# Products with the identity in the waits of TensorE, in a fused image-and-text transformer layer

## The chip, the cores and the metric

The kernel runs on one core of a Trainium2 chip. The metric is the device time of one execution in microseconds (us), here the median of several runs. TensorE (PE) does matrix products and transposes, VectorE (DVE), ScalarE (ACT) and GpSimd (POOL) the elementwise work, SyncE (SP) issues most of the transfers.

## The reference

Eight samples, each of 64 image tokens and 77 text tokens (141 tokens, 1128 in all), of 256 values, go through one layer in float32:

```python
h = patches(x) @ Wp.T + b + pos           # 16x16 patches, 768 values each
h = concatenate([h, txt], axis=1)
n = layernorm(h)
q = softplus(gelu(n @ q_w1.T + q_b1) @ q_w2.T + q_b2); k likewise
v = gelu(n @ v_w.T + v_b);  g = gelu(n @ g_w.T + g_b)
z = 1 / (einsum('bhcn,bhc->bhn', q, k.sum(-1)) * SCALE + 256)
A = einsum('bhcn,bhcm->bhnm', q, k)       # 16 x 16 per head
o = (einsum('bhnm,bhdm->bhdn', A, v) * SCALE + v) * z[:, :, None, :]
h = h + (o.reshape(...) * g) @ p_w.T + p_b
n = layernorm(h)
w = softmax of the top 2 of 8 experts of n @ Wg
h = h + sum over the 2 experts of w * ((silu(n @ W1) * (n @ W2)) @ W3)
      + (silu(n @ Ws1) * (n @ Ws2)) @ Ws3
```

## The kernel before

Every engine has one program, written out by hand in order; an engine works through its own instructions and waits on semaphores (`pe.wait_ge(sem, n)`) for the others. Nothing reorders the program of an engine, so work behind a wait is late with it. PSUM is one tensor `ps` of 8 banks of 512 float32 columns; `C` is 256, `P` is 128, `TI` is 4 (tiles of image tokens), `TF` is 9 (tiles of all tokens), `B` is 8.

TensorE's program goes through these stages:

1. **Image.** It transposes the patch weights `wpn` (line 1191, 12 transposes), then the image in three pairs of blocks `xrs` (line 1203, 8 transposes a pair). Ahead of each pair it waits for the copy of a colour plane that makes the patches contiguous: two of them are made by VectorE (line 791, semaphore `xr_d`), one by ScalarE (line 573, `xr_a`), each from a transfer. VectorE copies the first four blocks out of PSUM (line 795), after its two plane copies in program order, and ScalarE the last two (line 576). Then come the patch products (line 1240, 6 f32 products of 256 columns for each of 4 tiles), mixed with the transposes of the other weights (line 1212) and of the normed tokens (line 1230). VectorE takes each tile of patch products (line 838), adds positions and norms it.
2. **Layers of q, k, v, g** (lines 1274 and 1284).
3. **Attention**, in 4 pairs of samples: grams (lines 1304, 1305), sums (line 1313), `spread` of the inverses (line 1321, f32 products with the identity as the moving operand), the mixed values (lines 1334, 1337). VectorE multiplies with g, SyncE writes the result to `mix_dram` and loads it back by token rows as `xs` (line 372).
4. **Output projection.** `mix_turn(k)` transposes the `xs` rows of a group of two tiles (line 1349), waiting for each tile's load; ScalarE copies them; `project(k)` multiplies with the projection weights (line 1364); VectorE adds to the residual and takes the second norm; `turn2` transposes the normed rows (line 1374). For the last groups, `TI - 2`, `TI - 1` and `TI`, nothing else is left for TensorE in between.
5. **Shared expert, up** (line 1429), with the routing between its pieces on VectorE. GpSimd scatters the token rows into the slots of the experts (line 549), ScalarE and VectorE split the expert weights in a high and a low part.
6. **Shared expert, down**, for 7 tiles (line 1498), while the scatters end. Then TensorE waits for the first slot rows `sl_x`, which SyncE loads after the last scatter.
7. **25 slots of 128 token rows**: `x_turn` (line 1479) transposes the slot's rows, `up` (line 1514, 12 products), `h_turn` (line 1522), `down` (line 1532, 9 products), always with the next slot's `up` between a slot's `h_turn` and `down`. The last two shared tiles, the load of the scattered results and the final sum follow.

An f32 product counts as two TensorE instructions in the profile, a transpose as one.

Of the kernel before, what the change touches and what calls it, by code (L numbers as in the profile page):

```python
# [12 lines left out]
P = 128  # L13
# [6 lines left out]
C = 256  # L20
# [15 lines left out]
TI = B // 2  # L36
# [11 lines left out]
def rows_of(i):  # L48
    return P if i < TF - 1 else LAST


def fused_layer(nc, x, txt, Wp, tok_b, q_w1, q_b1, q_w2, q_b2, k_w1, k_b1, k_w2, k_b2, v_w, v_b,
# [11 lines left out]
    with ExitStack() as ctx:  # L64
        at = [-(-nc.sbuf_base // 32) * 32]

        def place(name, shape, dt=F32, where=None):

            size = 4
            for n in shape[1:]:  # L70
                size *= n
            size = -(-size // 32) * 32
            off = at[0] if where is None else where[0]
            t = nc.alloc_sbuf_tensor_at(name, shape, dt, offset=off)
            if where is None:
                at[0] += size
            else:
                where[0] += size
                assert where[0] <= where[1], (name, where)
            return t  # L80
# [127 lines left out]
        ident = place("ident", [P, P])  # L208
# [34 lines left out]
        ps = ctx.enter_context(nc.psum_tensor("ps", [P, 8, 512], F32))  # L243
# [102 lines left out]
        def hidden(m):  # L346

            return min(P, HS - m * P), slice(m * P, (m + 1) * P)
# [834 lines left out]
        def _(pe):  # L1183
            pe.wait_ge(k_ready, CONSTS)

            pe.wait_ge(ld_wp, 16)
            for f in range(3):
                for kt in (2 * f, 2 * f + 1):
# [6 lines left out]

            for q, f in enumerate(XORDER):
                if q % 2 == 0:
                    pe.wait_ge(*((xr_d, 1), (xr_d, 2), (xr_a, 1))[q // 2])
                if q >= 4:
                    pe.wait_ge(x_c, q - 3)  # L1200
                for w in range(4):
                    c0 = ((f % 2) * 4 + w) * P
                    ins = pe.transpose(ps[:, 4 + q % 4, w * P:(w + 1) * P], xrs[:, f // 2, c0:c0 + P], ident[:, :])
                ins.then_inc(x_t, 1)
# [33 lines left out]
            for i in range(TI):  # L1238
                for kt in range(KP):
                    ins = pe.matmul(ps[:, i, 0:C], patchT[:, kt, i * P:(i + 1) * P], wpT[:, kt, :],  # L1240
                                    start=(kt == 0), stop=(kt == KP - 1))
# [96 lines left out]
                                    mm3[:, b % 2, cs], start=True, stop=True)  # L1338
                ins.then_inc(at_o, 1)

            def mix_turn(k):

                for a, i in enumerate(GROUPS[k]):
                    n = rows_of(i)
                    pe.wait_ge(ld_xs[i], 16)
                    if k >= 1:
                        pe.wait_ge(xs_c, k)
                    for c in range(KC):
                        ins = pe.transpose(ps[:, 6, a * C + c * P:a * C + c * P + n], xs[0:n, i % XS, c * P:(c + 1) * P], ident[0:n, 0:n])
                    if n < P:  # L1350

                        for c in range(KC):
                            ins = pe.transpose(ps[:, 6, c * P + n:(c + 1) * P], xs[0:P - n, i % XS, c * P:(c + 1) * P],
                                               ident[0:P - n, 0:P - n])
                ins.then_inc(xs_t, 1)

            def project(k):
                pe.wait_ge(xs_c, k + 1)
                if k >= 1:
                    pe.wait_ge(h2_r, GROUPS[k][0])  # L1360
                for a, i in enumerate(GROUPS[k]):
                    n = rows_of(i)
                    for c in range(KC):
                        ins = pe.matmul(ps[0:n, 7, a * C:(a + 1) * C], xsT[:, a, c * P:c * P + n], pwT[:, c, :],  # L1364
                                        start=(c == 0), stop=(c == KC - 1))
                ins.then_inc(y_p, 1)

            def turn2(i):
                n = rows_of(i)
                pe.wait_ge(n2, i + 1)  # L1370
                if i >= 2:
                    pe.wait_ge(n2_l, i - 1)
                for c in range(KC):
                    ins = pe.transpose(ps[:, TURN2[i % 2], c * P:c * P + n], xn2[0:n, i, c * P:(c + 1) * P], ident[0:n, 0:n])
                ins.then_inc(n2_t, 1)
# [19 lines left out]
            for gp in range(TI):  # L1395
                more = gp + 1 < TI
                v = 3 * gp + 3
                gram(2 * gp)
                gram(2 * gp + 1)
                if more:  # L1400
                    layer2(v)
                    layer2(v + 1)
                sums(2 * gp)
                sums(2 * gp + 1)
                if more:
                    layer2(v + 2)
                if gp >= 1 and more:
                    mix_turn(gp - 1)
                spread(2 * gp)
                spread(2 * gp + 1)  # L1410
                if gp >= 1 and more:
                    project(gp - 1)
                mixed(2 * gp)
                mixed(2 * gp + 1)
# [17 lines left out]

            pe.wait_ge(sp_y, 3 * TI)
            mix_turn(TI - 2)
            project(TI - 2)
            mix_turn(TI - 1)
            turn2(0)
            turn2(1)
            project(TI - 1)
# [28 lines left out]
            for t in range(TF):  # L1468
                n = rows_of(t)
                ins = pe.matmul(ps[:, 4, RANKS + (t + 1) * E:RANKS + (TF + 1) * E], ones[0:n, :],  # L1470
                                both[0:n, t, :].unsqueeze(1).broadcast_to([n, TF - t, E]),
                                start=False, stop=(t == TF - 1), skip_group_check=True)
# [3 lines left out]
            def x_turn(s, j, i):  # L1476
                pe.wait_ge(sl_ld[j], 16 * (i + 1))
                for k in range(KC):
                    ins = pe.transpose(ps[:, 4 * j + k, 384:512], sl_x[:, j, k * P:(k + 1) * P], ident[:, :])  # L1479
                ins.then_inc(sl_tx, 1)  # L1480
# [8 lines left out]
            def shared_down(i, k0=0, k1=KS):  # L1489
                n = rows_of(i)  # L1490
                c, c0 = i * P // SW, i * P % SW
                if k0 == 0:
                    pe.wait_ge(s_h, CHUNK_DONE[c])
                    if i >= 4:
                        pe.wait_ge(s_o, i - 3)
                for k in range(k0, k1):
                    r = hidden(k)[0]
                    ins = pe.matmul(ps[0:n, DOWN[i % 4], 0:C], hsT[0:r, c, k, c0:c0 + n], ws3[0:r, k, :],  # L1498
                                    start=(k == 0), stop=(k == KS - 1))
                if k1 == KS:  # L1500
                    ins.then_inc(s_dn, 1)

            for i in range(BEFORE_SLOTS):
                shared_down(i)
            x_turn(0, 0, 0)


# [97 lines left out]
```

## Time and profile before

| | us |
|---|---|
| median of 3 runs | 328.11 (327.42 to 329.26) |
| the profiled execution | 327.57 |
| its span, first to last instruction | 325.8 |
| TensorE busy | 281.1 (86% of the span) |
| VectorE busy | 170.9 (52%) |
| ScalarE busy | 133.9 (41%) |
| GpSimd busy | 82.6 (25%) |
| PE share of the chain that ended last | 64% |
| transfers' share of it | 14% |

All durations in the text come from the profiled execution. The granted clock is the share of TensorE's full 2.4 GHz that the chip let it have: 1.00 is 2.4 GHz, 0.50 is 1.2 GHz; its mean over the span is 0.951. The chain that ended last is followed back from the last instruction, at each step to what released it. In a timeline, the number in brackets is the idle time of the engine ahead of the row and what ended it. A row of several instructions ends with the latency of the last, so the next row on the engine can begin before its end.

### The profile page before, as it was taken

How to read it: one execution, taken by the hardware profiler on the slowest of the kernel's cores; microseconds unless marked ns; L12 is line 12 of the kernel's file. 1: busy time of each engine (PE TensorE's matmuls, PEld its weight loads, DVE VectorE, ACT ScalarE, POOL GpSimd, SP SyncE). 2: the span in 40 equal slices, each digit the busy share in tenths (PEclk: the TensorE clock that was granted, in tenths of full speed). 3: DMA queues.
4: the chain of work that ended last, by engine and by line, in shares of the span. 5: the costliest groups of instructions: out<-in, count | busy, mean ns of one | idle time of the engine just before them, and what ended most of it. 6: DMA issues, size and time to landing. Idle time of an engine off the chain costs nothing.

```text
span 325.8 us, 5461 instructions
## 1 busy us (share of the span) xinstructions
PE 281.1 (86%) x1731; PEld 255.1 (78%) x1732; DVE 170.9 (52%) x403; ACT 133.9 (41%) x250; POOL 82.6 (25%) x99
## 2 busy tenths in 40 slices
PE   2269999999889989499979999589999999999950
PEld 2158899998687866389969977379999999999920
DVE  0157766586657663884484379432433343434226
ACT  2023465596451703442743294023443444344300
POOL 9405100036000200000740688401322232223210
PEclk9999999999999987699999999958999999999995
DMA  5983129949232563590000122331222122210048
GB/s 180 215 242 147 38 73 352 394 168 344 51 53 27 156 115 42 145 267 0 0 2 1 70 97 74 82 39 50 76 81 66 54 66 74 75 57 26 2 149 277
DMA packets 46217, 36.09 MB, mean 111 GB/s; under 512 B 24661, under 2 KB 41782, under 8 KB 46183
## 3 DMA queue, kind: packets, MB, share of 16 engines
q1 hardware_dynamic: 41855, 24.45, 27.3%
q0 software_dynamic: 3280, 8.78, 8.1%
q10 hardware_dynamic: 1064, 2.62, 2.6%
q8 instruction: 11, 0.18, 0.2%
q14 instruction: 7, 0.06, 0.1%
HBM read 25.02 MB, written 12.42 MB: 115 GB/s over the span
## 4 chain that ended last, share of the span: by engine, by line
PE 64%; DMA 14%; POOL 6%; DVE 6%; issue 5%; ACT 2%; SPq 1%; ACTq 1%; POOLq 0%; DVEq 0%
PE ps L1514 16%; PE ps L1532 8%; PE ps L1429 8%; POOL slot_dram L549 6%; PE ps L1274 6%; PE ps L1284 5%; DMA xst<-in_x_dram 5%; DMA mix_dram<-ogt 4%; PE ps L1240 4%; PE ps L1522 3%; DMA xs<-mix_dram 2%; PE ps L1364 2%; PE ps L1479 2%; DVE hb L1170 2%; PE ps L1334 1%
## 5 line engine op out<-in xcount | busy, mean ns | idle before, releaser
L557 POOL DMA_INDIRECT y_dram<-sl_y,idx x25 | 24.6, 986 | 79.0 <-ACT sl_y L755 79.0
L1514 PE MATMUL ps<-w12h,sl_xTh 128*128 x100 | 35.8, 358 | 0.2 <-issue 0.2
L1144 DVE TENSOR_TENSOR sl_hTl<-ps,sl_hTh 128x384 fp32r<-128x384 f32 x25 | 13.9, 558 | 37.8 <-ACT sl_hTh L749 37.8
L1514 PE MATMUL ps<-w12l,sl_xTh 128*128 x100 | 33.6, 336 | 0.0
L1514 PE MATMUL ps<-w12h,sl_xTl 128*128 x100 | 33.5, 335 | 0.0
L755 ACT ACTIVATE sl_y<-ps,gate 128x256 f32<-128x256 f32 x25 | 11.9, 475 | 42.4 <-PE ps L1532 42.4
L549 POOL DMA_INDIRECT slot_dram<-xn,posu x18 | 22.2, 1233 | 19.5 <-issue 19.5
L1498 PE MATMUL ps<-ws,hsT 128*128 128x256 f32 (+3 forms) x108 | 26.9, 394 | 0.0
L1429 PE MATMUL ps<-x2Th,ws12h 128*128 128x384 f32 (+1 forms) x72 | 24.7, 344 | 2.2 <-DVE hsT L1015 2.2
L1498 PEld LDWEIGHTS ps<-ws,hsT 128*128 128x128 f32 (+3 forms) x108 | 18.7, 186 | 7.3 <-issue 5.3
L1429 PE MATMUL ps<-x2Th,ws12l 128*128 128x384 f32 (+1 forms) x72 | 24.1, 335 | 0.0
L1429 PE MATMUL ps<-x2Tl,ws12h 128*128 128x384 f32 (+1 forms) x72 | 24.1, 334 | 0.0
L1149 DVE TENSOR_TENSOR sl_h<-sl_s,ps 128x352 f32<-128x352 f32 x25 | 13.0, 522 | 20.0 <-PE ps L1514 20.0
L1532 PE MATMUL ps<-w3h,sl_hTh 128*128 x75 | 21.0, 280 | 0.0
L1532 PE MATMUL ps<-w3l,sl_hTh 128*128 x75 | 21.0, 279 | 0.0
L1532 PE MATMUL ps<-w3h,sl_hTl 128*128 x75 | 21.0, 279 | 0.0
L539 POOL TENSOR_TENSOR w12l<-w,w12h 128x1408 fp32r<-128x1408 f32 x3 | 9.6, 3239 | 44.4 <-ACT w12h L685 44.4
L1514 PEld LDWEIGHTS ps<-w12h,sl_xTh 128*128 128x128 f32 x100 | 20.0, 200 | 0.6 <-issue 0.6
L1514 PEld LDWEIGHTS ps<-w12l,sl_xTh 128*128 128x128 f32 x100 | 20.0, 200 | 0.0
L1514 PEld LDWEIGHTS ps<-w12h,sl_xTl 128*128 128x128 f32 x100 | 19.8, 198 | 0.0
L681 ACT ACTIVATE sil<-ps 128x384 f32<-128x384 f32 (+3 forms) x18 | 8.7, 484 | 22.1 <-PE ps L1429 22.1
L1015 DVE TENSOR_TENSOR hsT<-sil,ps 128x384 f32<-128x384 f32 (+3 forms) x18 | 9.8, 544 | 15.2 <-ACT sil L681 15.0
(232 smaller groups left out, 721.6 us busy)
## 6 DMA issues: line engine op xcount, KB each, us to landing
w<-in_L_ffn_W_dram SPq DMA_DIRECT2D x16, 352.0 KB, 7.7
slot_dram<-empty POOLq DMA_DIRECT2D x1, 3250.0 KB, 12.9
sl_x<-slot_dram SPq DMA_DIRECT2D x25, 128.0 KB, 2.0
w<-in_L_ffn_W_dram SPq DMA_DIRECT2D x8, 256.0 KB, 4.4
ws<-in_L_ffn_Ws_dram SPq DMA_DIRECT2D x2, 704.0 KB, 5.2
hb<-h_dram SPq DMA_DIRECT2D x1, 1024.0 KB
xs<-mix_dram SPq DMA_DIRECT2D x8, 128.0 KB, 2.0
yb<-y_dram SPq DMA_DIRECT2D x4, 256.0 KB, 5.1
```

Of the source, the lines that this page charges most:

```text
L549: pool.indirect_dma_start(out=slot_dram, out_offset=bass.IndirectOffsetOnAxis(ap=posu[0:n, j, i:i + 1], axis=0), in_=xn2[0:n, i, :], in_of ...
L557: pool.indirect_dma_start(out=y_dram, out_offset=bass.IndirectOffsetOnAxis(ap=idx[:, s:s + 1], axis=0), in_=sl_y[:, s % 2, :], in_offset=N ...
L755: act.activation(sl_y[:, j, :], ps[:, 4 * j + 3, 0:C], ACT.Copy, scale=gate[:, bass.ds(s, 1)]).then_inc(sl_yr, 1)
L1144: dve.tensor_tensor(sl_hTl[:, j, :], ps[:, 4 * j + 2, 0:KH * P], sl_hTh[:, j, :], ALU.subtract).then_inc(sl_hl, 1)
L1149: dve.tensor_tensor(sl_h[:, j, :], sl_s[:, j, :], ps[:, 4 * j + 1, 0:H], ALU.mult).then_inc(sl_hr, 1)
L1240: ins = pe.matmul(ps[:, i, 0:C], patchT[:, kt, i * P:(i + 1) * P], wpT[:, kt, :], start=(kt == 0), stop=(kt == KP - 1))
L1274: ins = pe.matmul(ps[:, 4 + n % 4, 0:CW], lhs, rhs, start=(k + a == 0), stop=(k == KC - 1 and a == 2))
L1284: ins = pe.matmul(out, lhs[:, c128], rhs, start=(k + a == 0), stop=(k == KC - 1 and a == 2))
L1429: ins = pe.matmul(ps[:, PAIR[v % 2] + n, 0:rows_in(cs)], lhs[:, n, k, ms], rhs[:, k, cs], start=(k + a == 0), stop=(k == KC - 1 and a == 2))
L1498: ins = pe.matmul(ps[0:n, DOWN[i % 4], 0:C], hsT[0:r, c, k, c0:c0 + n], ws3[0:r, k, :], start=(k == 0), stop=(k == KS - 1))
L1514: ins = pe.matmul(ps[:, 4 * j + n, 0:H], x[:, j, k * P:(k + 1) * P], w[:, at12], start=(k == 0 and w is w12hf and x is sl_xTh), stop=(k == ...
L1532: ins = pe.matmul(ps[:, 4 * j + 3, 0:C], h[:, j, k * P:(k + 1) * P], w[:, at3], start=(k == 0 and w is w3hf and h is sl_hTh), stop=(k == K ...
```

## The change

A helper `spin(n, bank)` multiplies the identity by itself `n` times, a 128x128 f32 product, into columns 256 to 383 of a PSUM bank that nobody reads there. It is called on TensorE: 16, 12 and 12 times ahead of the waits for the three image pairs; 5 times between the transposes and the projection of group `TI - 2`; 18 times behind that projection; 14 times between the two tiles of group `TI - 1`; and 24 times between the shared down-products and the first slot's transposes. Nothing is removed or moved.

```diff
@@ tensor program
+            def spin(n, bank):
+
+                for _ in range(n):
+                    pe.matmul(ps[:, bank, C:C + P], ident[:, :], ident[:, :], start=True, stop=True)
+
...
             for q, f in enumerate(XORDER):
                 if q % 2 == 0:
+                    spin((16, 12, 12)[q // 2], TI - 1)
                     pe.wait_ge(*((xr_d, 1), (xr_d, 2), (xr_a, 1))[q // 2])
...
-            def mix_turn(k):
+            def mix_turn(k, spins=0):
 
                 for a, i in enumerate(GROUPS[k]):
                     n = rows_of(i)
+                    if a:
+                        spin(spins, 5)
                     pe.wait_ge(ld_xs[i], 16)
...
             pe.wait_ge(sp_y, 3 * TI)
             mix_turn(TI - 2)
+            spin(5, 5)
             project(TI - 2)
-            mix_turn(TI - 1)
+            spin(18, 5)
+            mix_turn(TI - 1, 14)
             turn2(0)
             turn2(1)
             project(TI - 1)
...
             for i in range(BEFORE_SLOTS):
                 shared_down(i)
+            spin(24, 3)
             x_turn(0, 0, 0)
```

## Rows read from the trace of the kernel before

**Rows 1.** The page: TensorE's granted clock in 40 slices of the span, in tenths.
```profile
PEclk9999999999999987699999999958999999999995
```

**Rows 2.** Chain of waits, image stage: start us, us, what.
```profile
20.40 1.97 PE ps L1203 x8
...
23.11 7.54 PE ps L1240 x24
30.64 1.75 PE ps L1212 x16
32.39 2.59 PE ps L1240 x12
```

**Rows 3.** Timeline of TensorE, first bursts: start us, us, what; in brackets the idle time before.
```profile
5.75 2.80 PE L1191 MATMUL ps<-ident,wpn 128*128 128x128 f32 x12 [5.75 <-DMA wpn<-in_L_tok_Wp_dram]
11.63 1.97 PE L1203 MATMUL ps<-ident,xrs 128*128 128x128 f32 x8 [3.09 <-DVE xrs L791]
```

**Rows 4.** Timeline of VectorE, image stage.
```profile
15.69 0.69 DVE L791 COPY xrs<-xst 128x1024 f32<-128x1024 f32 x1 [4.12 <-DMA xst<-in_x_dram]
...
28.09 0.20 DVE L809 RECIPROCAL rs<-rs 128x8 f32<-128x8 f32 x1 [1.47 <-ACT rs L580]
...
35.02 0.42 DVE L838 TENSOR_TENSOR hI<-ps,posb 128x256 f32<-128x256 f32 x1 [0.72 <-PE ps L1240]
...
39.02 0.42 DVE L838 TENSOR_TENSOR hI<-ps,posb 128x256 f32<-128x256 f32 x1 [0.96 <-PE ps L1240]
```

**Rows 5.** Windows: PE, PEld, DVE, ACT, POOL busy; clock, DMA share, GB/s.
```profile
119.60:126.38 6.78, 5.78 (x23) 4.84 (x24) 2.25 (x9) 0.00 (x0) 0.00 (x0) 0.50 0.34 56
126.38:133.20 6.82, 3.43 (x20) 2.47 (x19) 3.62 (x15) 3.79 (x5) 0.00 (x0) 1.00 0.52 62
133.20:140.00 6.80, 4.83 (x15) 3.66 (x16) 5.61 (x9) 2.49 (x4) 0.00 (x0) 0.50 0.70 207
211.70:221.90 10.20, 8.99 (x31) 7.77 (x32) 3.06 (x11) 2.51 (x6) 0.00 (x0) 0.50 0.32 47
```

**Rows 6.** Chain of waits, attention and last projections.
```profile
110.80 0.89 PE ps L1321 x8
...
121.61 2.07 PE ps L1321 x8
```

**Rows 7.** Timeline of TensorE, last projections.
```profile
127.11 0.60 PE L1349 MATMUL ps<-ident,xs 128*128 128x128 f32 x4
128.40 1.99 PE L1364 MATMUL ps<-pwT,xsT 128*128 128x256 f32 x8 [0.69 <-ACT xsT L623]
133.09 0.61 PE L1349 MATMUL ps<-ident,xs 128*128 128x128 f32 x2 [2.70 <-DMA xs<-mix_dram]
135.68 0.69 PE L1349 MATMUL ps<-ident,xs 128*128 128x128 f32 x2 [1.97 <-DMA xs<-mix_dram]
...
137.05 3.45 PE L1364 MATMUL ps<-pwT,xsT 128*128 128x256 f32 x8
140.34 0.60 PE L1374 MATMUL ps<-ident,xn 128*128 128x128 f32 x4
```

**Rows 8.** Timeline of TensorE, end of shared products and first slots.
```profile
205.72 2.08 PE L1498 MATMUL ps<-ws,hsT 128*128 128x256 f32 x8
211.59 0.61 PE L1479 MATMUL ps<-ident,sl_x 128*128 128x128 f32 x2 [3.79 <-DMA sl_x<-slot_dram]
212.58 0.66 PE L1479 MATMUL ps<-ident,sl_x 128*128 128x128 f32 x2 [0.37 <-DMA sl_x<-slot_dram]
213.40 0.66 PE L1514 MATMUL ps<-w12h,sl_xTh 128*128 x1 [0.16 <-issue]
...
217.96 0.90 PE L1522 MATMUL ps<-ident,sl_h 128*128 128x128 f32 x3 [0.68 <-DVE sl_h L1149]
...
222.32 0.28 PE L1532 MATMUL ps<-w3h,sl_hTh 128*128 x1
```

**Rows 9.** Chain of waits, up-products of a slot at the high clock.
```profile
224.08 1.94 PE ps L1514 x12
```

## The prediction, made before the changed kernel was run

> **What bounds the kernel now.** I read the granted clock over the whole span first, because the change only adds TensorE work and can pay only through the clock. The page's slices show it high nearly everywhere, with a dent at slices 15 to 17 and one at 27 and 28 [rows 1]. The windows put numbers on it: 0.50, which is the 1.2 GHz level, from 119.6 to 126.4 us, again from 133.2 to 140.0, and from 211.7 to 221.9; between them it is 1.00, the 2.4 GHz level [rows 5]. The printed clock is 1.00 from the start, but the durations say otherwise: 8 image transposes take 1.97 us at 20.40, while 16 weight transposes of the same shape take 1.75 us at 30.64, 0.109 us each; and 24 patch products take 7.54 us where 12 later ones take 2.59, 0.216 us each [rows 2]. So TensorE is slow until inside those 24: 7.54 - 24 x 0.216 = 2.36 us are lost, which at double time is about 11 products or 4.7 us, and the rise is at about 27.8. I then read the chain of waits to see which slow stretches lie on the path. The third image burst, the patch products and the slow attention work are PE pieces of it [rows 2, 6]; the projections and first slots are too, with transfers in front of them for which TensorE waits 2.70, 1.97 and 3.79 us [rows 7, 8].
>
> **What lets the clock rise.** It rose after 4.7 us of unbroken work from 23.11, after 4.8 us from 121.61, and 4.3 us after 135.68 [rows 2, 5, 6, 7]. At the slots, work starts at 213.40 but breaks for 0.68 us at 217.3, and the rise comes at 221.9, 8.5 us after the start [rows 5, 8]. It fell after a stretch with 2.70 us of idle (130.4 to 133.1) and after one with 3.79 us (207.8 to 211.6) [rows 5, 7, 8]. So filling waits with real products should hold it.
>
> **Price of one spin.** No row is identity times identity. The nearest is line 1321, an f32 product with the identity as its moving operand and the same 128x128 output: 4 products (8 instructions, since an f32 product is two) take 0.89 us at the high clock and 2.07 at the low [rows 6]. I take 0.2225 us high. Doubled this is 0.445 low; the row itself gives 0.52, and both are kept.
>
> **Image transposes: +16, +12, +12 spins.** They are queued in TensorE ahead of the wait for the image, so the whole TensorE queue stands behind them. The first 16 start when the weight transposes end, at 8.55, in a wait of 3.09 us [rows 3]. With a rise 4.7 us later, at 13.25, 10.6 spins run at 0.445 and 5.4 at 0.2225 (1.2 us): they end at 14.45 instead of the 11.63 at which the transposes could begin. That costs nothing yet, since DVE would copy the first patches only after its second image copy, which ends at 16.38 [rows 4]. Then 8 transposes x 0.109 = 0.87, 12 spins = 2.67, 0.87, 2.67: the third burst begins at 21.54 instead of 20.40 [rows 2], is done with its latency at 22.57 instead of 22.37, and the ACT copy behind it (0.74 us as before) lets the patch products start at 23.3 instead of 23.11. They take 24 x 0.216 = 5.18 instead of 7.54 and end at 28.5 instead of 30.65: **2.15 us** won on TensorE. Bounds: a rise only after all 16 spins gives 15.67, or 16.85 at 0.52 each, and a gain of 0.9 down to a loss of 0.25; an early rise gives up to 3.3.
> What is late next is DVE. From 28.09, where its run begins after a chain from the text load that the change doesn't touch, to its last copy of the patch products at 39.02 it idles only 0.72 + 0.96 us, both times for TensorE [rows 4]. Its work can start no earlier, so the gain there is cut to **1.7 us**. Everything until the attention follows on PE, DVE and ACT in turn and moves with it as one; I see no transfer there that would keep its own time.
> A rule of the Trainium skill bears on where the rise comes. The bursts of transposes at 5.75 and 11.63 did not raise the clock, since the one at 20.40 is slow too [rows 2, 3], but each is too short to decide. "TensorE: Matmul & The Clock Gate", Part 4, states that transposes do not count as activity for the gate. If they counted, the first 12 (from 5.75) would bring the rise to 5.75 + 4.7 = 10.45 and the first spins would end at 13.05; by the rule it is 14.45. Both give 1.7 us in the sum, because DVE cuts the gain.
>
> **Attention.** Nothing is added there, and the fall at 119.6 has its cause in that stage. I leave it at 0.
>
> **Projections: +5, +18, +14 spins.** The 4 transposes of mix_turn(TI - 2) issue until 127.55; 5 spins (1.11) stand where ACT's copy made a wait of 0.69 [rows 7], so the projection begins at 128.65, issues for 1.73 and ends at 130.4. 18 spins (4.0) last until 134.4; the rows of xs for it were there at 133.1 [rows 7]. Two transposes, then 14 spins (3.1) until 137.7, where the last rows of xs were there at 135.68: **2.0 us late**. Behind these spins stand the transpose, turn2, the projection, and through DVE and ACT the second norm. From there the path runs at the high clock: transposes 0.2, copy and latencies some 0.9, projection at 138.8, 8 x 0.216 = 1.73, end of issue at 140.5. Before, the projection began at 137.05 and the next transposes at 140.34 [rows 7]. So the stage wins 3.3 - 1.75 = 1.55 us in the projection, 0.3 in the transposes and loses 2.0: **+0.1 us**, nothing. Bounds: -0.5 if the spins are a little shorter, and +3.7 as below.
>
> **Slots: +24 spins.** TensorE issues its last shared product until 207.6 (8 x 0.216 after 205.72, with a little loss) and is then idle, 3.79 us by the row behind it [rows 8]. 24 x 0.2225 = 5.34 end at 212.95, so the first transposes are 1.35 us late (before: 211.59). The second pair, before at 212.58, now follows at once. From the first pair to the first up-products it took 213.40 - 211.59 = 1.81 us through ACT and DVE; some 0.3 of it was slow TensorE, so they start at 212.95 + 1.5 = 214.4, 1.0 us late. Then the clock is high: from here to the first down-products it took 222.32 - 213.40 = 8.92 us; at the high clock it is 12 products in 1.94 [rows 9] and 0.2 of latency, the 0.68 of idle time for DVE, 5 transposes x 0.109 = 0.55, and 12 products again 1.94, in all 5.3. They start at 219.7 instead of 222.32: **2.6 us** won. The slots after it follow on TensorE, products on products [rows 9], so nothing takes it back. The load of the third slot waits for the first transposes and moves with them, 1.35 us; its own transposes come 4.8 us after those, and nothing before showed them waiting (they follow the work of 217.96 directly), so I cost it at nothing. Bounds: if the clock still falls, the stage loses the 1.0; if the up-products had to wait for nothing but the spins, it wins 3.0.
>
> **Sum.** The profiled run took 327.57 us around a span of 325.8. 327.57 - 1.7 + 0.1 - 2.6 = 323.4. The median of the runs before is 328.11, 0.54 above the profiled one, so on that scale I forecast **323.9 us**, 1.3% less.
>
> **Rivals.**
> (a) The fall at 119.6 moves away. The low stretch follows half-array products and small idle times, and the work arrives 1.7 us earlier in the span; should the clock hold, the stage wins what 6.8 us at the low clock cost, 1.18 us in the row of line 1321 alone (2.07 against 0.89) and by the share of busy time about 2.5 in all: 321.4 [rows 5, 6]. For it: 3 runs before spread over 1.8 us, so something of this kind differs from run to run. Against it: the cause itself is untouched. "TensorE: Matmul & The Clock Gate", Part 1, states that the number of slow matmuls of one kernel differs between executions. Chance 0.10.
> (b) The clock rises later after 121.6, and the projections' spins run slow, back to back, where idle time was. Each us of low clock after 127.1 then costs half a us, as all of it is TensorE work. A rise some 3 us later (129.5; the slots' rise took 8.5 us from 213.4) costs 5 spins 1.1, the 8 products 1.7 and 0.9 ahead of them, less 0.4 already counted: +3.3, 327.2. Chance 0.17.
> (c) **Slower**: the identity, nearly all zeros, does not count as work, so spins run at the low clock and hold nothing. At the images 16 spins end at 15.67, each burst takes 1.74 and each 12 spins 5.34: the third burst ends at 31.8 instead of 22.4, 9.4 us late, the products still start slow, and the slots lose 1.0 more: some 338 at the least. It decides at the first 16 spins: unless the clock rises by about 18 us the images lose. Against it: line 1321, with the identity streaming, was 2.07 of the 4.8 us ahead of the rise at 126.4 [rows 5, 6]. A milder form is (b) with a rise after 136, where 8.4 us of low clock eat the whole gain. Chance 0.09 in all.
> (d) The spins do as meant, but DVE or the transfers take back most of the image gain and the slot spins end later than 213: a gain under 0.5%, about 327. Chance 0.07.
>
> **How the numbers follow.** Forecast 0.57 with its own 322 to 326; (a) 0.10, (b) 0.17, (c) 0.09, (d) 0.07. 0.5%, about what a measurement of this kernel can tell from no change, is 1.64 us, that is below 326.5. Forecast and (a) are faster, with a part of (b): 0.74. Same: 0.17. Slower: 0.09. The range leaves out (c) and a little of the far ends: 321.0 to 328.0.
>
> **What would show it.** The patch products of line 1240: 24 in 5.2 us, from about 23.3. DVE without idle time between 28 and 39. The clock at 1.00 from 126.4 to the end, with no low stretch at 133 to 140 and none at 212 to 222. The last transpose of the second-last group at about 137.7 - 1.7 = 136 in the new span. First down-products 2.6 us earlier relative to the end of the shared products. The forecast is wrong if the first 16 spins don't end by 15.5, or if a low stretch covers any of the 37 spins.

## The result, and the profile after

| | before | after |
|---|---|---|
| median of 14 runs | 328.79 us (327.33 to 329.75) | 326.72 us (324.10 to 329.66) |
| the profiled execution, its span | 327.57, 325.8 | 328.11, 326.1 |

The ratio is 0.9926, 95% interval 0.9903 to 0.9949: 2.1 us less on the medians, about half of the forecast. The ratio leaves out two executions of the changed kernel, 329.03 and 329.66 us, as too far above its fastest; the medians have them. The changed kernel spreads over 5.6 us, and its profiled execution lies 1.4 us above its median, 0.5 above the profiled one of before; so I read each stage by its own length, and the stages that decide over several profiles. The low clock at the slots is gone from the page (slices 27 and 28 in [rows 1]), the dent at 15 and 16 stays, and there is a new one at slice 6:

```profile
PEclk9999979999999986999999999999999999999995
```

The chain of waits of the changed kernel (start us, us, what) begins not with the image but with the load of the text, and the layers of q and k (line 1280, before 1274) start at 41.36, as before at 41.39. The first 18 instructions of that line take 4.89 us; before it was 3.34, the last row here, from the chain of the kernel before.

```profile
3.10 21.82 DMA tx<-in_txt_dram
...
41.36 4.89 PE ps L1280 x18
...
47.12 15.48 PE ps L1280 x90
```

```profile
41.39 3.34 PE ps L1274 x18
```

TensorE's timeline shows the image stage as forecast. The spins are over by 13.3; the patch products take 5.42 us instead of 7.54 [rows 2]. Behind them stands a new wait of 1.06 us for a weight load:

```profile
5.70 2.80 PE L1196 MATMUL ps<-ident,wpn 128*128 128x128 f32 x12 [5.70 <-DMA wpn<-in_L_tok_Wp_dram]
8.30 5.17 PE L1189 MATMUL ps<-ident 128*128 128x128 f32 x32
...
14.18 2.84 PE L1189 MATMUL ps<-ident 128*128 128x128 f32 x24
...
21.16 1.09 PE L1209 MATMUL ps<-ident,xrs 128*128 128x128 f32 x8 [0.26 <-ACT xrs L573]
23.04 5.42 PE L1246 MATMUL ps<-wpT,patchT 128*128 128x256 f32 x24 [0.79 <-issue]
29.51 1.97 PE L1218 MATMUL ps<-ident,wnat 128*128 128x128 f32 x16 [1.06 <-DMA wnat<-in_L_attn_p_w_dram]
```

The windows (columns as in [rows 5]) show the clock. Idle time in front of line 1280 is followed by a **new low stretch from 42.0 to 45.4**: of the 3.4 us ahead of it TensorE works 1.64. In the kernel before it works 2.06 us of the same window (the last row here is that kernel's), and no low stretch follows. The one behind the grams is there as before; the spins of the projections and slots hold the clock high:

```profile
38.60:42.00 3.40, 1.64 (x14) 1.28 (x13) 3.23 (x13) 1.64 (x4) 0.00 (x0) 1.00 0.19 45
42.00:45.40 3.40, 3.40 (x13) 3.40 (x12) 1.02 (x4) 2.23 (x3) 0.00 (x0) 0.50 0.02 5
120.70:127.60 6.90, 6.35 (x26) 5.09 (x27) 2.04 (x8) 0.00 (x0) 0.00 (x0) 0.52 0.27 50
130.40:138.60 8.20, 8.20 (x72) 8.10 (x71) 5.71 (x17) 3.19 (x4) 0.00 (x0) 1.00 0.62 132
209.40:215.00 5.60, 5.60 (x51) 5.60 (x51) 0.54 (x2) 0.00 (x0) 0.18 (x1) 1.00 0.58 75
```

```profile
38.60:42.00 3.40, 2.06 (x17) 1.72 (x16) 2.68 (x11) 1.53 (x4) 0.00 (x0) 1.00 0.16 39
```

At the projections TensorE reaches the last xs transposes at 138.56 and line 1437 (before: 1429) at 144.41. From the last line 1327 (before: 1321) this is 22.14 us, where before it was 142.73 - 121.61 = 21.12 ([rows 6]; the last row here is the kernel before):

```profile
122.27 2.07 PE L1327 MATMUL ps<-ident,zr 128*128 128x128 f32 x8 [0.46 <-DVE zr L903]
...
131.20 4.18 PE L1189 MATMUL ps<-ident 128*128 128x128 f32 x36
135.22 0.38 PE L1357 MATMUL ps<-ident,xs 128*128 128x128 f32 x2
...
138.56 0.38 PE L1357 MATMUL ps<-ident,xs 128*128 128x128 f32 x2
...
143.12 1.08 PE L1372 MATMUL ps<-pwT,xsT 128*104 128x256 f32 x4 [0.65 <-DVE hb L932]
144.41 0.41 PE L1437 MATMUL ps<-x2Th,ws12h 128*128 128x384 f32 x1 [0.21 <-DVE x2Tl L994]
```

```profile
142.73 0.41 PE L1429 MATMUL ps<-x2Th,ws12h 128*128 128x384 f32 x1
```

VectorE's timeline tells what was late next: the split of the shared weights (line 924) stands in its queue ahead of the residual add (line 932), for which TensorE waits 0.65 us at 143.12:

```profile
140.56 1.75 DVE L924 TENSOR_TENSOR ws12l<-ws,ws12h 128x1536 fp32r<-128x1536 f32 x1
142.22 0.75 DVE L932 TENSOR_TENSOR hb<-ps,hb 128x256 f32<-128x256 f32 x2
```

At the slots the spins end at 214.9, and the first down-products start at 221.84, 12.37 us after the last shared product ended (209.47 in the chain). Before it was 222.32 - 207.80 = 14.52 [rows 8]:

```profile
209.40 5.62 PE L1189 MATMUL ps<-ident 128*128 128x128 f32 x48
214.86 0.60 PE L1489 MATMUL ps<-ident,sl_x 128*128 128x128 f32 x4
216.43 0.42 PE L1525 MATMUL ps<-w12h,sl_xTh 128*128 x1 [0.97 <-DVE sl_xTl L1111]
...
221.84 0.28 PE L1543 MATMUL ps<-w3h,sl_hTh 128*128 x1
```

### The profile page after: what moved, and what is told of

It reads as the page before. It is cut to its first block, busy times and chain, and to the rows that moved or that the text cites. A ratio compares the mean times of both kernels' runs of the same rounds, so it can differ in the third digit from the quotient of the medians.

```text
span 326.1 us, 5865 instructions
## 1 busy us (share of the span) xinstructions
PE 295.9 (91%) x1933; PEld 272.4 (84%) x1934; DVE 170.0 (52%) x403; ACT 133.9 (41%) x250; POOL 82.2 (25%) x99
## 3 DMA queue, kind: packets, MB, share of 16 engines
HBM read 25.02 MB, written 12.42 MB: 115 GB/s over the span
## 4 chain that ended last, share of the span: by engine, by line
PE 72%; DMA 11%; DVE 9%; ACT 3%; issue 2%; SPq 1%; POOLq 0%; DVEq 0%; ACTq 0%
PE ps L1525 15%; PE ps L1437 11%; PE ps L1543 8%; PE ps L1508 7%; DMA tx<-in_txt_dram 7%; PE ps L1280 6%; PE ps L1290 6%; PE ps L1189 4%; PE ps L1533 3%; DMA yb<-y_dram 2%; PE ps L1489 2%; PE ps L1311 2%; PE ps L1310 2%; PE ps L1372 1%; PE ps L1340 1%
## 5 line engine op out<-in xcount | busy, mean ns | idle before, releaser
L1525 PE MATMUL ps<-w12h,sl_xTh 128*128 x100 | 34.3, 343 | 1.0 <-DVE sl_xTl L1111 1.0
L1525 PE MATMUL ps<-w12l,sl_xTh 128*128 x100 | 32.4, 324 | 0.0
L1525 PE MATMUL ps<-w12h,sl_xTl 128*128 x100 | 32.3, 323 | 0.0
L755 ACT ACTIVATE sl_y<-ps,gate 128x256 f32<-128x256 f32 x25 | 11.9, 475 | 41.9 <-PE ps L1543 41.9
L1189 PE MATMUL ps<-ident 128*128 128x128 f32 x202 | 25.2, 285 | 0.0
L1189 PEld LDWEIGHTS ps<-ident 128*128 128x128 f32 x202 | 24.7, 202 | 0.4 <-issue 0.3
L1437 PE MATMUL ps<-x2Th,ws12l 128*128 128x384 f32 (+1 forms) x72 | 24.1, 335 | 0.0
L1437 PE MATMUL ps<-x2Tl,ws12h 128*128 128x384 f32 (+1 forms) x72 | 24.1, 335 | 0.0
L539 POOL TENSOR_TENSOR w12l<-w,w12h 128x1408 fp32r<-128x1408 f32 x3 | 9.6, 3239 | 45.4 <-ACT w12h L685 45.4
L1525 PEld LDWEIGHTS ps<-w12h,sl_xTh 128*128 128x128 f32 x100 | 18.9, 189 | 1.2 <-issue 1.2
L1525 PEld LDWEIGHTS ps<-w12l,sl_xTh 128*128 128x128 f32 x100 | 18.8, 188 | 0.0
L1525 PEld LDWEIGHTS ps<-w12h,sl_xTl 128*128 128x128 f32 x100 | 18.8, 188 | 0.0
```

Source lines behind the costliest of these rows:

```text
L755: act.activation(sl_y[:, j, :], ps[:, 4 * j + 3, 0:C], ACT.Copy, scale=gate[:, bass.ds(s, 1)]).then_inc(sl_yr, 1)
L1189: pe.matmul(ps[:, bank, C:C + P], ident[:, :], ident[:, :], start=True, stop=True)
L1437: ins = pe.matmul(ps[:, PAIR[v % 2] + n, 0:rows_in(cs)], lhs[:, n, k, ms], rhs[:, k, cs], start=(k + a == 0), stop=(k == KC - 1 and a == 2))
L1525: ins = pe.matmul(ps[:, 4 * j + n, 0:H], x[:, j, k * P:(k + 1) * P], w[:, at12], start=(k == 0 and w is w12hf and x is sl_xTh), stop=(k == ...
```

## The experiments

Every kernel is the kernel before with the parts named; e7, e9, e13, e14, e15 and e16 are e4 (image spins and hold) with the edit shown, e12 is e1 with it. Lengths are read from the profile of each: **L** is the start of the layers (line 1274 or its like), **proj** the time from the last `spread` (line 1321) to the first shared up-product (line 1429), **slots** from the end of the shared products to the first down-products. Each length comes from one profile. Kernels with one run stand beside a run of before from their own chip, which for e16 took 333.61 us, so their times say little.

| kernel | median (runs) | ratio, 95% | text used | L | proj | slots |
|---|---|---|---|---|---|---|
| before | 328.79 (14) | | 23.06 | 41.39 | 21.12 | 14.52 |
| after | 326.72 (14) | 0.9926 (0.9903 to 0.9949) | 25.02 | 41.36 | 22.14 | 12.37 |
| e1 image | 327.52 (12) | 0.9967 (0.9931 to 1.0003) | 24.75 | 41.09 | 21.07 | 14.53 |
| e2 projections | 327.54 (12) | 1.0000 (0.9969 to 1.0031) | 23.72 | 41.55 | 21.96 | 12.81 |
| e3 slots | 327.34 (12) | 0.9962 (0.9931 to 0.9993) | 23.94 | 43.14 | 21.20 | 12.38 |
| e4 image, hold | 327.11 (12) | 0.9962 (0.9933 to 0.9991) | 24.70 | 41.04 | 21.15 | 14.57 |
| e5 all, shorter | 325.55 (6) | 0.9871 (0.9821 to 0.9921) | 24.10 | 40.44 | 20.18 | 10.91 |
| e6 projections, shorter | 328.49 (1) | | 23.81 | 42.50 | 20.01 | 12.86 |
| e7 text | 326.70 (10) | 0.9952 (0.9920 to 0.9984) | 24.86 | 41.20 | 21.43 | 14.72 |
| e8 attention | 328.77 (1) | | 23.74 | 43.09 | 20.73 | 12.86 |
| e9 wide | 326.71 (10) | 0.9947 (0.9909 to 0.9985) | 23.52 | 39.85 | 21.18 | 14.70 |
| e15 wide again | 326.90 (1) | | 23.13 | 39.48 | 21.02 | 14.57 |
| e16 loop | 324.38 (1) | | 23.58 | 39.91 | 20.55 | 12.84 |
| e12 one column | 334.43 (1) | | 24.07 | 48.69 | 21.50 | 14.62 |
| e13 wide, one column | 334.02 (1) | | 25.96 | 45.41 | 20.94 | 14.65 |
| e14 the same, 14 and 14 | 336.73 (1) | | 26.76 | 48.32 | 21.16 | 14.64 |
| e10 all, wide, routing | 322.59 (6) | 0.9851 (0.9802 to 0.9900) | 23.26 | 39.59 | 20.28 | 11.02 |
| e11 all, narrow, routing | 321.61 (6) | 0.9823 (0.9785 to 0.9860) | 25.70 | 42.03 | 20.04 | 10.92 |
| e18 = e11 again | 322.44 (6) | 0.9829 (0.9781 to 0.9876) | 25.34 | 41.68 | 19.93 | 10.96 |
| e17 = e11 with loops | 322.71 (6) | 0.9802 (0.9750 to 0.9855) | 23.93 | 40.64 | 20.11 | 10.99 |

**One part at a time.** e1 keeps the image spins, e2 those of the projections, e3 those of the slots:

```diff
 e1 e2 e3
 +   -   -    spin((16, 12, 12)[q // 2], TI - 1)
 -   +   -    spin(5, 5) / spin(18, 5) / mix_turn(TI - 1, 14)
 -   -   +    spin(24, 3)
```

> Only the image spins (16, 12, 12); the projections and the slots as before. Theory: TensorE's own gain of about 2.1 us on the patch products (24 instructions in 5.4 instead of 7.54 us) is there, but the layers of q and k can't start before VectorE and the text load allow it, so line 1280 starts at 41 us +-1 as before and the median is within 1 us of before (ratio 0.997 to 1.003). Rival (the prediction): the gain of 1.7 us arrives, line 1280 starts near 39.7 us, ratio 0.995.

> Only the spins around the last projections (5, 18, 14). Theory: they end about 2 us behind the rows of xs they wait beside, and the high clock doesn't pay that back because VectorE's own order (split of the shared weights, line 924, ahead of the residual add, line 932) is moved with them: +0.9 us, ratio 1.003. Rival (the prediction): +0.1 us, ratio 1.000. A third: a low clock covers the spins in part of the runs, up to +3 us and a wide spread.

> Only the 24 spins ahead of the slots. Both the theory and the prediction: no low clock behind the shared products, the way from their end to the first down-products 2.2 to 2.6 us shorter, ratio 0.992 to 0.993; so this part alone would be the whole gain measured for the change. Rival: the shorter way is lost in the loop and the final loads, ratio over 0.996.

The three ratios multiply to 0.993, that of the change: as far as the intervals tell (0.003 and more each way), its parts neither help nor hinder one another. e1: 0.9967 lies between theory and prediction and its interval holds both; its profile is the theory's (L at 41.09). But "as before" rests on one profile of before. In the five profiles without image spins (before, e2, e3, e6, e8) L is 41.39 to 43.14, 42.3 on average; in e3 and e8 the clock rises later and the patch products take 8.29 and 8.33 us. In the seven with narrow image spins it is 40.44 to 42.03, 41.3 on average. So the image spins bring the layers about 1 us forward, which is e1's 1.1 us. The new low stretch is in it too:

```profile
41.70:44.60 2.90, 2.90 (x11) 2.90 (x11) 0.79 (x3) 1.37 (x2) 0.00 (x0) 0.50 0.02 6
```

e2 takes nothing off. Its chain of waits shows VectorE behind the 28 spin instructions, first the split, then the residual add, and 21.96 us for the stage:

```profile
121.38 2.07 PE ps L1326 x8
...
134.52 3.13 PE ps L1189 x28
...
139.56 1.66 DVE ws12l L924
141.23 0.68 DVE hb L932 x2
...
143.34 2.35 PE ps L1436 x12
```

The theory's +0.9 us is in the stage (0.84), but not in the median, whose interval, up to 1.0031, doesn't exclude it; there was no low clock over the spins.

e3: the stage takes 12.38 us, as in the changed kernel (12.37), but its 0.9962 is only half of the 0.992 to 0.993 expected: 1.2 us. One reason can be seen in the table. Without these spins the stage takes 14.5 to 14.7 us in nine profiles, but 12.8 to 12.9 in four (e2, e6, e8, e16): there the clock rises by itself over 3 us earlier, and the spins could win only 0.5 us. The profile of before is one of the nine. How often its other executions have the early rise isn't shown, but their mean clocks speak for seldom: with the late rise the mean is 0.951, as in its profile, and 3.4 us less of low clock would make it 0.956. Of its 83 executions on record beside the experiments 44 have 0.950 to 0.952 and one has 0.957 (an early rise with one more low stretch elsewhere would hide in the 44).

The rival is not excluded either: from the first down-products to the end of the span it takes 104.02 us in e3 and 103.48 in before, and over all profiles 103.6 to 104.3 with slot spins (seven), 103.4 to 104.2 without (thirteen), 0.2 more with them on average. Where e3's other 1 us went stays open.

The slot spins' timeline in e3:

```profile
210.13 5.63 PE L1189 MATMUL ps<-ident 128*128 128x128 f32 x48
215.59 0.60 PE L1486 MATMUL ps<-ident,sl_x 128*128 128x128 f32 x4
```

**Holding the clock ahead of the layers (e4).**

```diff
+            pe.wait_ge(w_l, 4)
+            spin(5, 5)
             pe.wait_ge(pads, 6)
             for n, (c, w, m) in enumerate(P1):
```

> The image spins and 5 more spins into bank 5 right ahead of line 1280, where TensorE waits 1.2 us for VectorE. Theory: the changed kernel's fall of the clock at 42.0 us, which costs 1.5 us, comes from idle time and transposes ahead of line 1280; with the spins there it is gone, and the time is up to 1.5 us below the kernel with image spins alone where that has the fall. Rival: the fall was due to something else or rare, and the two kernels have the same time.

The low stretch at 42 is gone (windows of e4), and the first 18 instructions of the layers take 3.35 us instead of e1's 4.90. So it takes the idle time there to bring it about; alone it isn't enough, since before has 1.34 us of it at the same place and no fall. In e4's profile the clock falls once more at 89.0, in the attention, and the median is only 0.4 us under e1's, not more than the scatter: the idle-time theory stands, its price in the median does not show.

```profile
40.00:42.00 2.00, 1.95 (x15) 1.76 (x14) 1.90 (x9) 0.48 (x2) 0.00 (x0) 1.00 0.30 74
42.00:44.00 2.00, 2.00 (x13) 2.00 (x13) 0.44 (x2) 1.57 (x2) 0.00 (x0) 1.00 0.00 0
```

**Spins that end with the wait (e5, e6).** e5 has all of the change with 3, 12 and 10 spins at the projections, 17 ahead of the slots, and the hold. e6 has only the projections' part of that.

```diff
-            spin(5, 5)
+            spin(3, 5)
...
-            spin(18, 5)
-            mix_turn(TI - 1, 14)
+            spin(12, 5)
+            mix_turn(TI - 1, 10)
...
-            spin(24, 3)
+            spin(17, 3)
```

> All the spins of the change but fewer where they ended late: 3, 12 and 10 instead of 5, 18 and 14 at the projections, 17 instead of 24 ahead of the slots, and the 5 spins ahead of line 1280. Theory: the image stage stays where the text load and VectorE put it, the projections win some 1.5 us against the changed kernel, the slots start 1.5 us earlier: some 3 us under the changed kernel's median of 326.7, ratio to before 0.984 to 0.989. Rival: spins that end before the wait does let the clock fall again, and the time is that of the changed kernel or above.

> Only the projections' spins, 3, 12 and 10. Theory: the loss of 0.9 us from the last line 1321 to the first line 1429 (22.0 us against 21.1 before) came from spins ending 2 us late; it turns into a gain of 0.5 to 1 us (20.1 to 20.6). Rival: VectorE's queue alone sets it, whatever the number of spins: 21 to 22 us.

As the theory had it. In e6 the projections' stage takes 20.01 us (122 to 137 us of TensorE's timeline), 1.95 less than with the longer spins and 1.1 less than before. e6 is one profile, but the table bears it out: 19.9 to 20.3 us in the six with the shorter spins, 20.5 to 21.5 in the twelve without any. The last transposes now start at 137.18, right when xs is there:

```profile
123.07 2.07 PE L1326 MATMUL ps<-ident,zr 128*128 128x128 f32 x8 [0.46 <-DVE zr L903]
...
134.62 0.44 PE L1356 MATMUL ps<-ident,xs 128*128 128x128 f32 x2 [0.22 <-DMA xs<-mix_dram]
...
137.18 0.44 PE L1356 MATMUL ps<-ident,xs 128*128 128x128 f32 x2
```

In e5 the slots' stage takes 10.91, another 1.46 us less. Here too the spins end where the transfer lands:

```profile
209.51 4.06 PE L1189 MATMUL ps<-ident 128*128 128x128 f32 x34
213.45 0.44 PE L1491 MATMUL ps<-ident,sl_x 128*128 128x128 f32 x2
...
215.08 0.42 PE L1527 MATMUL ps<-w12h,sl_xTh 128*128 x1 [0.55 <-DVE sl_xTl L1111]
```

e5's ratio, 0.9871, is within what was expected; its median is 1.2 us under the changed kernel's, not 3. Its windows show what takes from it: a low stretch of about 10 us behind the wait of the routing (2.24 us, line 1439), which neither before nor after had in their profiles (e6 has one of 3 us at the same place):

```profile
166.80:176.60 9.80, 9.80 (x40) 9.80 (x39) 2.23 (x10) 1.78 (x3) 0.00 (x0) 0.50 0.00 0
```

Its cost can be read: from the first shared up-product to the end of the shared products it takes 69.81 us in e5 and 66.60 in e6, and 65.05 to 65.08 in all the other profiles. Most of e5's executions seem to have it: one has a mean clock of 0.971 and took 321.92 us, the other five 0.956 to 0.965 and 324.9 to 327.4 us.

**The text load (e7).** SyncE holds the third of the seven weight loads back until the last colour plane of the image has landed:

```diff
             for n, w in enumerate((q_w1, k_w1, v_w, g_w, q_w2, k_w2, p_w)):
+                if n == 2:
+                    sp_.wait_ge(ld_x[1], 32)
```

> The kernel with image spins and the hold, and SyncE waits for the last colour plane ahead of the third of seven weight loads, so that the text load has fewer transfers beside it. Theory: with image spins the text's landing sets when line 1280 starts, 16.3 us later (24.7 and 41.0); the text lands at 22 or earlier and line 1280 starts at 39 to 39.7, unless the weights then land after 28.5, which TensorE would wait for. Rival: line 1280 stays at 41 even with an early text.

The edit didn't make the text earlier (24.86), so it tells nothing of an early text. What it adds is one more case of the relation: with narrow image spins line 1280 starts 16.3 us behind the text's first use in all of after, e1, e4, e5, e7, e11 and e18, whose texts come at 24.1 to 25.7. Between them VectorE idles only the 1.47 us for ScalarE that it idles in before too ([rows 4], 28.09).

**Attention (e8).**

```diff
                 sums(2 * gp)
+                if not more:
+                    spin(2, 5)
                 sums(2 * gp + 1)
+                if not more:
+                    spin(2, 5)
```

> Only two times 2 spins around the last pair's second sums, where TensorE has two short waits at the fall of the clock at 119.6. Theory: the fall comes from the grams ahead of them, full of products of 64 and 77 rows, so the fall stays, and the rise comes at the same time or some 3 us earlier; gain 0 to 1.5 us by 127. Rival: it came from the idle time, and there is no low clock between 119 and 127.

The fall stays though the idle time is filled: it comes at 122.1 as in e3, whose layers start at the same time (43.14 and 43.09), but now while TensorE is busy. The rise comes at 128.9 as in e3, and the four spins, slow, take 2.0 us where 1.1 were idle. The idle time is not the cause of this fall. That the grams are was only argued.

**Why is the text late? (e9, e15, e12, e13, e14, e16.)** In e9 and e15 the image spins are 4, 3 and 3 products of 512 columns. In e12 they are products of one column, as many as in the change. e13 and e14 add 18 and 12, or 14 and 14, one-column products to the wide ones. e16 has the change's products in loops:

```diff
-                    spin((16, 12, 12)[q // 2], TI - 1)
+e9:                 for _ in range((4, 3, 3)[q // 2]):
+                        pe.matmul(ps[:, TI - 1, :], ident[:, :], wpn[:, 0, 0:512], start=True, stop=True)
+e12:                for _ in range((16, 12, 12)[q // 2]):
+                        pe.matmul(ps[:, TI - 1, C:C + 1], ident[:, :], ident[:, 0:1], start=True, stop=True)
+e16:                with pe.Fori(0, (4, 3, 3)[q // 2]) as _i:
+                        spin(4, TI - 1)
```

> The image spins and the hold, but the 16, 12 and 12 spins of 128 columns are 4, 3 and 3 products of 512 columns (the patch weights as the moving operand): the same busy time in a quarter of the instructions. In five profiles with the narrow image spins the text was used at 24.1 to 25.0 us, in five without at 23.1 to 23.9, and only those with them show a packet batch of the instruction queue ahead of 25 us. Theory: the longer program's instruction fetch beside the loads makes the text late; then it is used at 23.1 to 23.9 here and line 1280 starts 16.3 us behind it, at 39.4 to 40.2. Rival: the lateness has another cause tied to a busy TensorE, the text comes at 24 to 25 and line 1280 starts at 40.4 to 41.4.

> The wide image spins and the hold once more, for the same chip: fetch behind 25 us, text used at 23.1 to 23.9, line 1280 16.3 us behind it.

> The image spins alone, in the same number of instructions (16, 12, 12 products), but each of one column instead of 128, so the longer program is there and nearly none of the array's work. Theory of the instruction fetch: the instruction queue moves a batch ahead of 25 us and the text is used at 24.1 to 25.0 us, though TensorE does little; the clock rises as in the kernel before, so the 24 patch products take 7 to 8.3 us. Rival: the spins' array work makes the text late; then the text is used at 23.1 to 23.9 here.

> The wide image spins with 18 and 12 products of one column behind those of the first two waits, to make the program as long as with the narrow spins. Theory of the instruction fetch: its batch moves from 25 to 30 us back to 20 to 25, and the text is used at 24.1 us or later, 16.3 us ahead of line 1280. Rival: the text is used at 23.1 to 23.9 as with the wide spins alone, and the length of the program is not the cause.

> The same with 14 and 14, as a second profile of the same question: fetch ahead of 25 us and text at 24.1 or later by the theory, 23.1 to 23.9 by the rival.

> The same 16, 12 and 12 narrow image spins and the hold, but as a loop over 4 spins run 4, 3 and 3 times, so that the program is hardly longer than before. Theory of the instruction fetch: the batch of the instruction queue comes well behind 21 us and the text is used at 23.1 to 23.9. Rival: the work itself makes the text late, and it is used at 24.1 to 25.7 with the batch late or early.

e9 and e15 came out as the theory has it: text at 23.52 and 23.13, line 1274's like at 39.85 and 39.48, both 16.3 us later. e12, e13 and e14 (334.43, 334.02 and 336.73 us) told nothing of the text: their one-column products held up the image transposes, VectorE was still busy with the patches, and used the text without having waited for it. e16 is the clean one. Its spins run as in the change (5.17, 2.84 and 2.84 us), its program is short, and the image gain arrives, with no wait for the weights at 28.36:

```profile
8.41 5.17 PE L1189 MATMUL ps<-ident 128*128 128x128 f32 x32
...
23.10 5.42 PE L1247 MATMUL ps<-wpT,patchT 128*128 128x256 f32 x24 [0.79 <-issue]
28.36 1.91 PE L1219 MATMUL ps<-ident,wnat 128*128 128x128 f32 x16
```

Its chain of waits has the text at 23.58 and the layers at 39.91:

```profile
23.58 2.71 DVE st L801 x8
...
39.91 3.35 PE ps L1283 x18
```

The transfer rows of the instruction queue: in the changed kernel a batch moves between 21.5 and 22.0 us, ahead of the text's landing; in e16 between 25.0 and 25.5 (packets, MB, share of 16 engines in this half us):

```profile
q8 instruction: 1, 0.02, 13.2%
```

```profile
q8 instruction: 1, 0.02, 14.8%
```

In all seven profiles of unrolled narrow spins the batch comes at 20.5 to 22.0, in those with loops at 25.0 to 27.5 (two), with wide spins at 28.5 to 30.5 (three), without image spins at 34.5 to 36.5 (five). So the late text goes with the **length of the unrolled program**, not with the array's work: the same work in loops or in wide products has it early. The two groups lie close (up to 23.94 and from 24.10), they are 1.4 us apart on average, and how a batch this small would cost the text that much is not shown.

**Together (e10, e11, e17, e18).** e5 with 9 spins in the wait of the routing; e10 has the wide image spins, e17 the loops, e11 and e18 the narrow ones.

```diff
             for v in range(KS + 3, KS + 5):
+                if v == KS + 4:
+                    spin(9, 5)
                 shared_up(v)
```

> e5's spins with the wide image products, and 9 spins in the wait of the routing (166 us), where the profile of e5 shows the clock fall for 10 us. Theory: no low clock but the one after the grams of the last pair (119); up to 4 us under e5 where that has the fall, median 321 to 324.5, ratio 0.977 to 0.985. Rival: the fall at 166 is rare, and the median is e5's, 325.5.

> The same with the narrow image spins of the change. Theory of the instruction fetch: 0.5 to 1 us above e10. Rival: the same time as e10. Against e5 it shows the routing's spins alone: lower by 0 to 4 us run by run, so a lower median and a smaller spread.

> e11 with the image spins as loops. Theory: line 1280 starts near 39.9, the last line 1321 near 120 and the median is 1 to 2 us under e11's, 320 to 321. Rival: a fall of the clock in the attention or another wait gives the image gain back, and the median is e11's.

> e11 once more beside it: 321 to 323 us, line 1280 at 41 or later.

e11 and e18 take 321.6 and 322.4 us, 3 to 4 under e5, with ratios of 0.982 and 0.983 where the change has 0.993; their intervals lie below its own, so they beat both kernels. Against a profile that has no fall there the routing's spins win nothing: the stage from the first shared up-product to the end of the shared products is 65.1 us in e11 and e18 as in before. What they take away is the fall that e5 has. The routing's wait shrinks to 0.24 us and no low stretch follows (e11):

```profile
164.49 2.17 PE L1189 MATMUL ps<-ident 128*128 128x128 f32 x18
166.90 0.41 PE L1439 MATMUL ps<-x2Th,ws12h 128*128 128x384 f32 x1 [0.24 <-DVE hsT L1015]
```

The earlier layers of e10 and e17 don't show in the end: 322.6 and 322.7 against 321.6 and 322.4. The rival holds in the medians. Part of it can be seen: e10's clock falls at 75 for 3.4 us and e17's at 89.4, as do e9's at 75, e15's at 88 and e4's at 89.0, always in the attention, and in none of the profiles of after, e1, e5, e7, e11 and e18. But e16 has no such fall with its layers at 39.91, and e3 and e8 have one at 91 with theirs at 43.1, so it is not tied to early layers alone. The start of the last `spread` is 121.04 in both e17 and e18, though the layers start 1.04 us apart. (In e17 they start 16.7 us behind the text, since TensorE waits for a weight load until 29.66.)

## Why the prediction was wrong

**Direction right, size wrong**: 4.2 us forecast, 2.1 measured; by the experiments one at a time 1.1 for the image (forecast 1.7), 0 for the projections (-0.1), 1.2 for the slots (2.6), each within about 1 us. Both signs that it named for being wrong stayed away (the first 16 spins ended by 13.3, no low stretch covers the 37), and yet the sum was off: they watched TensorE alone. By its steps:

- **Image, -1.7: this step failed.** TensorE's part was right (2.1 us on the patch products, third burst and products nearly when worked out). The sentence that failed is that VectorE's run begins "after a chain from the text load that the change doesn't touch". The text is used later in every kernel with unrolled narrow spins (24.1 to 25.7 in seven profiles; 23.1 to 23.9 in the five without image spins and in the five of e9, e10, e15, e16 and e17), 1.3 us on average against those without, and 2.0 in after against before. So of a gain of 2.3 us on average behind the text's use (16.3 us to the layers instead of 17.8 to 19.4) about 1 us is left; in the two profiles of before and after nothing is. The cap was rightly seen: with the text at 23.06 the relation of 16.3 us gives 39.4 for line 1280, and e16 does it with 39.91 after 23.58. What was wrong was to take the text's landing from one trace as a constant. A second miss is behind it: TensorE now waits for VectorE ahead of line 1280, and in after and e1 the clock falls there, which costs 1.5 us on the first 18 instructions. I had listed no idle time that the change would create.
- **Projections, +0.1: the stage cost 0.8 to 1.0** (21.96 and 22.14 against 21.12). The spins are as worked out: the last pair of transposes starts 138.56 - 127.92 = 10.6 us behind the first ones, 137.7 - 127.11 in the forecast. The term that was off is what the high clock gives back behind them: from the last pair to line 1437 it takes 144.41 - 138.56 = 5.85 us, before 142.73 - 135.68 = 7.05, so 1.2 won where the forecast had 1.85; another 0.15 is lost ahead of the first transposes. Left out was VectorE's order: I followed the path on TensorE and not the split of the shared weights, 1.7 us, which starts behind x2 and delays the residual add. The larger loss is the one that was forecast, spins that end 2 us late: e6 has the same wait of 0.65 us for VectorE at 141.79 and still wins 1.95 against e2. The median of e2 doesn't show the cost.
- **Slots, -2.6: mis-sized.** In the profile it was -2.15: from the end of the shared products the sum had 11.9 us and the trace has 12.37, over three steps of which none is off by more than 0.25. But the gain is 2.15 only against a kernel whose clock rises late. In four of the thirteen profiles without slot spins it rises early, and the gain would be 0.5. The ratio of e3, 0.9962, is 1.2 us; that early rises make up the difference is not shown, and the mean clocks on record speak against it. So the larger part of the miss, 1.4 us, lies in this term, and its cause stays open. I had the 8.5 us of the slow rise as one row, set beside three of 4.3 to 4.8, and priced the stage by the one.
- **The price of a spin, 0.2225 at the high clock, held**: 18 spins issue in 4.02 us (131.20 to 135.22), 24 in 5.46 (209.40 to 214.86).
- **The rise**: 32 instructions in 5.17 us against 0.111 each leave 1.5 us lost, so the clock was low for about 3 us of spins; in e5 (4.47 us) for 1.7. It rose 1.7 to 3 us after the first spin and 4.3 to 5.6 after the first transpose, where the rows of before gave 4.3 to 4.8 of unbroken work, and e3 had 6 (24.10 to about 30.3, from its 8.29 us). That speaks for the transposes having counted, without showing it. The Trainium skill states the opposite in "TensorE: Matmul & The Clock Gate", Part 4: a transpose doesn't count as TensorE being busy in the same way. Here the sum was the same by both.
- **Rivals**: (d), the gain taken back at the image stage and spins that end late, named the right places and was given 0.07; its figure, about 327, is the one that came out. (a), (b) and (c) are not what happened: the fall behind the grams stayed; the rise came at 127.3, ahead of the first of the 37 spins at 128.35, so that they ran at the high clock; and the identity products held the clock.

## What to carry to other kernels

Filling a wait of TensorE pays only if the filling ends about where the wait ended: here 7 slot spins too many cost 1.5 us and 12 at the projections 2.0, as much as the clock gave. Price it against several profiles of the kernel before, since the same low stretch lasts 10 us in some profiles here and 7 in others, and look for the waits that the gain itself will open, which need filling as well. Where loads run beside the filling, try it as a loop: unrolled, it went with a later text here, by 1.4 us on average, though the final time did not show the difference (e17 and e18).

## What the runs showed of the hardware

Products of one column are no cheap filling. In e12, 32 such instructions took 6.83 us, 0.21 each, as much as 128 columns at the low clock (0.22), and though TensorE was busy nearly without a break from 7.9 us on, the patch products at 30.73 still started slow (7.21 us):

```profile
7.92 6.83 PE L1204 MATMUL ps<-ident 128*128 128x1 f32 x32
...
23.07 5.12 PE L1204 MATMUL ps<-ident 128*128 128x1 f32 x24
...
30.73 7.21 PE L1247 MATMUL ps<-wpT,patchT 128*128 128x256 f32 x24 [0.73 <-issue]
```

And 2.24 us of idle time on TensorE can be followed by a low stretch in one execution (e5 at 166.8, for about 10 us) and not in another (before, 2.25 us at 165.9), with the same instructions around it.
